# Starting the adjacency loads of the second token phase from GpSimd instead of the sync engine

### What does this kernel compute?

```python
x = x + _L0_gnn_ref(_layernorm(x), adj, ...)      # one head, mask = (adj == 0) * -1e9, three layer norms
x = x + _L0_ffn_ref(_layernorm(x), ...)           # the one best expert of 8 for each token
x = x + _L1_gnn_ref(_layernorm(x), adj, ...)      # four heads, below
x = x + _L1_ffn_ref(_layernorm(x), ...)           # the two best experts of 8

# _L1_gnn_ref
scores = jnp.einsum('bnhd,bmhd->bhnm', q, k) * scale
mask = (adj.astype(bool) | eye)[:, None, :, :]
scores = jnp.where(mask, scores, min_val)
out = jnp.einsum('bhnm,bmhd->bnhd', jax.nn.softmax(scores, axis=-1), v)
return jax.nn.relu(out @ Wo + bo)
```

### Which lines change?

In `gnn1` the adjacency of groups 0 and 1 is still loaded by the sync engine. From group 2 on, GpSimd begins the load of group g+2 right behind its `mask` of group g, once that mask is done. The load brings a pair of semaphores of its own (those that counted the `x_plus` chunks in `gnn0`), and `mask` waits on them. Sizes, buffers and the lists of stages stay.

```diff
+        adj_renewed = plus_made
...
             def wait_adj(self, eng, g):
-                eng.wait_ge(adj_loaded[g % ADJ_BUFS], 16 * nth_use(self.name, groups, ADJ_BUFS, g))
+                if self.name == "gnn1" and g >= ADJ_BUFS:
+                    eng.wait_ge(adj_renewed[g % ADJ_BUFS], 16 * (groups // PLUS // 2 + g // ADJ_BUFS))
+                else:
+                    eng.wait_ge(adj_loaded[g % ADJ_BUFS], 16 * nth_use(self.name, groups, ADJ_BUFS, g))
...
                 for g in range(groups):
                     load_x(p, g)
-                    if g >= ADJ_BUFS:
-                        load_adj(p, g)
...
+            def load_adj(p, g):
+                assert ADJ_BUFS == 2
+                p.wait(pool, "mask", g - ADJ_BUFS)
+                pool.dma_start(adj_in[g % ADJ_BUFS][:, :, :], adj_g[g]).then_inc(adj_renewed[g % ADJ_BUFS], 16)
...
                 for stage, g in order(name, "POOL", groups):
                     step(phases[name], stage, g)
+                    if name == "gnn1" and stage == "mask" and g + ADJ_BUFS < groups:
+                        load_adj(phases[name], g + ADJ_BUFS)
```

### Where does the old version spend its time?

One profiled execution on the slowest core, in us unless ns is written; L12 is line 12 of the kernel. 1 busy time (PEld: TensorE's weight loads), 2 busy tenths in 40 slices (PEclk: granted clock), 3 DMA queues, 4 the chain that ended last, 5 costly groups with the idle time before them and its releaser, 6 DMA issues.

```text
span 1602.5 us, 49971 instructions
## 1 busy us (share of the span) xinstructions
PE 1413.5 (88%) x12839; PEld 1153.9 (72%) x12901; DVE 1258.0 (79%) x6574; ACT 1247.7 (78%) x3999; POOL 1000.3 (62%) x1052
## 2 busy tenths in 40 slices
PE   6899999999974999999688888888888379999997
PEld 4677767777743999998465655556555179999997
DVE  6999999999883665555368888888877568888886
ACT  3899999999962565555498888888887169998886
POOL 5669899888783555544436666666665435555554
PEclk9999999999997999999899999999999689999999
DMA  9525653342102222222201112112110422222221
GB/s 213 157 86 154 175 148 117 103 133 62 37 29 57 72 71 72 69 72 64 68 28 60 59 61 73 51 58 60 60 60 23 69 58 69 70 71 67 65 71 29
DMA packets 160776, 125.01 MB, mean 78 GB/s; under 512 B 18453, under 2 KB 145218, under 8 KB 159478
## 3 DMA queue, kind: packets, MB, share of 16 engines
q1 hardware_dynamic: 138668, 77.66, 18.3%
q0 software_dynamic: 18624, 42.65, 8.7%
q10 hardware_dynamic: 3210, 1.50, 0.6%
HBM read 76.54 MB, written 55.80 MB: 83 GB/s over the span
## 4 chain that ended last, share of the span: by engine, by line
PE 61%; ACT 21%; issue 9%; DVE 5%; DMA 1%; POOL 1%; SPq 1%; another core or an unknown queue 0%; ACTq 0%; DVEq 0%; POOLq 0%
PE bank L903 16%; PE bank L917 16%; PE bank L722 6%; ACT prob L985 5%; PE bank L749 5%; PE bank L839 4%; ACT z_ln L1011 3%; ACT probT L956 3%; PE bank L780 2%; PE bank L889 2%; PE bank L732 2%; PE bank L849 2%; PE bank L775 2%; ACT kT L956 2%; ACT xnT L956 1%
## 5 line engine op out<-in xcount | busy, mean ns | idle before, releaser
L1066 ACT ACTIVATE z1T<-bank,cols 128x128 f32<-128x128 f32 x776 | 221.5, 368 | 118.1 <-PE bank L903 103.5
L664 POOL DMA_INDIRECT sorted_gnn<-y_out,slot x256 | 264.0, 1031 | 70.3 <-issue 53.5
L670 POOL DMA_INDIRECT out<-yb,x_res x155 | 158.5, 1023 | 164.9 <-issue 115.8
L670 POOL DMA_INDIRECT x<-yb,x_res x135 | 132.7, 983 | 142.2 <-issue 73.7
L641 POOL TENSOR_TENSOR rstd_ln<-ve_ln,half_neg 128x4 f32<-128x4 f32 x160 | 164.7, 1035 | 89.5 <-DVE ve_ln L1154 88.1
L917 PE MATMUL bank<-w_down,z1T 128*128 x1552 | 209.0, 278 | 5.6 <-ACT z1T L1066 5.4
L917 PEld LDWEIGHTS bank<-w_down,z1T 128*128 128x128 f32 x1552 | 191.0, 193 | 8.1 <-issue 7.6
L985 ACT ACTIVATE prob<-bank,far 128x128 f32<-128x128 f32 x512 | 183.6, 399 | 2.2 <-DVE far L1291 2.2
L1410 DVE SCALAR_TENSOR_TENSOR x_res<-down_b,x_res 128x128 f32<-128x128 f32 x445 | 154.4, 347 | 6.4 <-issue 2.5
L903 PE MATMUL bank<-sw,f_w 128*128 128x128 f32 x1080 | 144.5, 277 | 0.0
L1066 ACT ACTIVATE z2T<-bank,cols 128x128 f32<-128x128 f32 x384 | 109.5, 369 | 42.1 <-PE bank L903 35.2
(11 more groups left out here) (248 smaller groups left out, 3929.7 us busy)
## 6 DMA issues: line engine op xcount, KB each, us to landing
x_res<-sorted_gnn SPq DMA_DIRECT2D x290, 66.5 KB
adj_in<-in_adj SPq DMA_DIRECT2D x64, 256.0 KB
x_in<-in_x SPq DMA_DIRECT2D x32, 256.0 KB
x_plus<-lnf_b SPq DMA_DIRECT2D x8, 1024.0 KB
x_plus<-in_x POOLq DMA_DIRECT2D x8, 1024.0 KB
x_res<-x_plus SPq DMA_DIRECT2D x32, 256.0 KB
x_in<-x SPq DMA_DIRECT2D x32, 256.0 KB
sorted_gnn<-y_out,slot POOLq DMA_INDIRECT x256
```

Source lines behind the costliest of these rows:

```text
L664: pool.indirect_dma_start(sorted_rows[name], bass.IndirectOffsetOnAxis(slot[g % 2][:, t:t + 1], 0), y[:, t, :], None).then_inc(scattered[g ...
L670: pool.indirect_dma_start({"exp0": x2, "exp1": out_rows}[phase], bass.IndirectOffsetOnAxis(row_in[b % ROW_BUFS][:, TOKEN:TOKEN + 1].bitcas ...
L1066: last = act.activation(hb[b % 3][:, c, :], bank[2 + b % 3][:, c * P:(c + 1) * P], ACT.Gelu, bias=cols[:, bass.ds(at, 1)] if two else cols ...
```

### What were the times without the change?

| | |
|---|---|
| median of the timed runs | 1607.29 us |
| the profiled execution's own time | 1604.19 us |
| its span | 1602.5 us |
| TensorE (PE) busy | 1413.5 us, 88% |
| VectorE (DVE) busy | 1258.0 us, 79% |
| ScalarE (ACT) busy | 1247.7 us, 78% |
| GpSimd (POOL) busy | 1000.3 us, 62% |
| packets of the sync engine's DMA queue (q1) | 77.66 MB, 18.3% of 16 DMA engines |
| packets of GpSimd's DMA queue (q0) | 42.65 MB, 8.7% |
| from 1000 to 1100 us (in `gnn1`): PE, DVE, ACT, POOL busy | 85.26, 82.30, 86.69, 67.36 us |

### What was expected?

The prediction took a loop through TensorE, ScalarE and VectorE to bound the second token phase, not adjacency loads. Loop about 0 plus 0.7 us at the phase's start: 1607.3 + 0.7 = 1608.0 us, range 1603.5 to 1616.

### Faster or slower?

Change in run time: +0.20%.

The changed kernel takes 1610.8 us (median of 27 runs, 1605.21 to 1617.77), the kernel before 1607.13 us (27 runs, 1601.62 to 1611.14). The ratio is 1.0020, 95% interval 1.0011 to 1.0030: about 3.2 us slower, clear of noise and under 0.3%. The profiled execution took 1610.28 us, its span is 1608.5 us.

A forecast was written before the change was run, and what follows sets the result against it.

The forecast's parts named there:

- the step on the loop: Second token phase, steady loop: the added GpSimd issues cost about 0, absorbed by idle time and room behind it.
- no change that counts: Whole kernel: time within 0.3% of the kernel before, chance 0.73.
- The rival: Second token phase, from the experiments: loads' transfers in GpSimd's queue cost the time, about 3 us; no chance given.
- Earlier loads and fewer waits of the sync engine return nothing: Adjacency loads: an earlier start and fewer sync engine waits return next to nothing; masks waited once, for 0.4 us.
- An issue costs 1.2 us with its wait: GpSimd, second token phase: each of 30 issues takes 1.2 us, from a 0.96 us row plus the mask wait.
- The fear that it grows with the pieces of the load: Strongest way to slower: four pieces make an issue 3.8 us, kernel about 1620 us; slower by over 0.3%, chance 0.21.
- Two issues ahead of the first power cost 0.7 us: Start of second token phase: 2 x 1.2 us less 1.72 us idle time gives 0.7 us, once.
- Nothing follows from that delay: Start of second token phase: only the 0.7 us delay was counted, once, with no further loss.
- 2.4 us of room: Steady loop: the spread of the denominators ends 2.4 us before TensorE takes it.
- The 2.9 us of room behind the power: Steady loop: the layer norm's power ends 2.9 us before its VectorE reader starts, covering groups with shorter gaps.
- The gap of 1.37 us absorbs the issue: Steady loop: GpSimd idles 1.37 us between mask and power, so most groups absorb the 1.2 us issue.

### Why the range held and the step on the loop failed

The change made the kernel 0.20% slower, 3.2 us by the ratio, where 0.7 us were forecast and no change that counts. The time, 1610.8 us, lies in the forecast range. **Main cause:** GpSimd's own time for beginning the loads, 0.82 to 0.88 us and usually 0.29 us of waiting each. In most groups it fits the idle time before the layer norm's power. At the phase's start and at a few places of the loop it does not, and then all that GpSimd does next is late: the first power came 7.70 instead of 6.83 us after the last store of the expert phase, and four of 29 periods of the loop were longer, by 2.16 us together. The profiled executions are further apart than the medians, 6.0 us of span. Of these the phase's start (from the last store of the expert phase to the first residual) is 2.86 us, of which 0.87 us are the late power and 2.0 us a longer stretch at TensorE's lower clock; the loop is 2.07 us; what follows is 0.6 us shorter; and 1.64 us stand ahead of the phase, where all the kernels do the same and the ten traces are spread over 4.5 us. So 2.9 us, the power and the loop, are GpSimd's delay in this pair; that this is near the 3.2 us of the medians is in part chance.

The rival, that the loads' way through GpSimd's queue costs the time, does not fit: 26 of the 29 periods had a load in that queue and 25 of 29 agree, no mask waited for a load, and with the same 30 loads begun one instruction later in GpSimd's list, behind the power, the kernel took 1621.12 us on a chip where the changed kernel took 1608.7. A filler of the same length in the loop, with no load, was not tried.

- *Earlier loads and fewer waits of the sync engine return nothing.* Held. The masks had waited 0.4 us for loads in the whole kernel before; none of the 29 periods between the first 30 residuals became shorter by more than 0.1 us.
- *An issue costs 1.2 us with its wait.* Held in the loop: 0.88 + 0.29 = 1.17 us. It was luck in part, for the row it came from is no plain load but one that adds 1 MB to rows in memory. The fear that it grows with the pieces of the load did not come true: 0.82 to 0.88 us for four pieces of 512 bytes per partition, against 0.91 to 1.14 us for the eight 1 MB transfers of the first phase. The Trainium skill (Perfetto Trace Analysis, DMA Instruction — SWDGE (GPSIMD)) says that the profiler's end of such an instruction is the end of the making of descriptors, and not of the transfer. The trace of after agrees in so far as GpSimd starts its next mask 0.03 us behind the issue's end, and the first packets in GpSimd's queue there come 1.4 us after the issue's end (784.26 and 782.85 us); the mask that needs the load never waited for it.
- *Two issues ahead of the first power cost 0.7 us.* Right in kind and too small. The direct delay was 0.87 us (7.70 against 6.83 us after the last store), for the two issues with their gaps took 2.59 us and not 2.4. With the adjacency of groups 2 and 3 back on the sync engine the power came at 6.50 and 6.60 us. Two idle powers put in the same place, and no load moved, gave 7.50 us.
- *Nothing follows from that delay.* This was not in the sum, and in the profiled pair 2.0 us follow: TensorE, which had idled 11 to 12 us, began the phase at 1.2 GHz, and the upper level came back at the key product in before (about 792.1 us), at the scores in after (about 799.7 us). With twelve idle matmuls ahead of the phase the clock stayed at 2.4 GHz, and the changed kernel's start fell from 39.43 to 35.52 us. But the length of the slow stretch is not set by the delay alone: the changed kernel had a start of 37.77 us in another run, and with the adjacency of groups 2 and 3 begun by the sync engine, and so with the power on time, there was one of 38.41 us. The Trainium skill (TensorE: Matmul & The Clock Gate, Part 1: The HAM clock gate) says that the lower clock is the resting state, that work releases it, and that the cost varies from run to run of one kernel; these traces agree. The long stretch came in three of four traces with a late power and in one of four with the power on time; whether the delay makes it more frequent stays open. With only the two loads of the start begun by GpSimd the kernel took 3.7 us more on one chip, which is more than 0.87 us and fits such a rise but does not prove it.
- *In the steady loop the sum is about 0, since the spread of the denominators has 2.4 us of room.* **This step failed.** The forecast took the spread's room from TensorE's weight load that uses it, 2.4 us later. It left out what stands behind the spread in GpSimd's list, an indirect store, and that has hardly any room: in 258 of 260 groups of ten traces the next maximum on VectorE starts 0.40 to 0.69 us after that store ends. With every load begun behind the power instead of ahead of it, the powers were on time, and the spread (3.50 against 2.75 us after the residual) would still have been in time for its reader by the forecast's count; but the store ended at 4.67 instead of 3.95 us, the maximum started at 5.22 instead of 4.55, and the kernel took 1621.12 us, 1.04% more, about 0.67 us in most groups. The 2.9 us of room behind the power was of no use for the same reason. The group that was read is also no usual one: there the kernel before already had a late store and a period of 14.93 us, and the power's reader came 2.9 us after it where 2.2 us is usual.
- *The gap of 1.37 us absorbs the issue.* True of most groups: 25 of 29 periods agree within 0.1 us. But one group was read for all. One had a gap of 0.25 us and became 0.82 us longer. In another the issue waited 1.69 us with no releaser in the profile: 0.87 us longer, and 0.23 us in the next. In a third the issue waited 0.92 us: 0.24 us longer. Both other traces with all loads of the loop begun ahead of the power are longer at the same four places. With the start's loads back on the sync engine the 29 periods still took 414.00 us, against 412.27 and 412.33 us in the two traces with all loads on the sync engine, and the kernel was 0.15% slower (interval 0.02% to 0.28%).

On one chip the 28 loads of the loop cost nothing that could be measured (ratio 1.0003, up to 1.0016), and the two of the start 0.23%. How the loss splits between start and loop may thus differ from chip to chip; the intervals overlap, and the changed kernel itself was not timed on that chip. On two others it lost 0.20 and 0.22%. Why the maximum goes with the store the records do not show. Its scores are recorded at the same 3.4 us after the residual in both kernels, though the maximum that waits for them starts at 4.63 us in one and 5.22 us in the other (11th group of the kernel before and of the kernel with the loads behind the power). So here the matmul records hide the delay.

### What carries over to other kernels?

Before an instruction is put into an engine's idle gap, list that gap over all groups, not in one, and look at the phase's start by itself: the few short gaps set the price. Count the room of a late instruction not only up to its own reader but also for all that stands behind it in its engine's list, stores included: here a store with next to no room set the price. Matmul records can show room that is not there, so test it with a filler instruction of the same length. A load that nobody waits for gains nothing by an earlier start, and its issue costs the engine that begins it.

### What did the runs show of the hardware that was not expected?

- A plain load of 256 KB in 512-byte pieces holds GpSimd for 0.82 to 0.91 us, no longer than the transfers of 1 MB in longer pieces (0.91 to 1.14 us). With 30 loads moved, the sync engine's queue lost 15840 packets (528 for each load) and GpSimd's gained 2400 (80 for each).
- The maximum on VectorE that waits for TensorE's scores starts 0.40 to 0.69 us after the end of an indirect store on GpSimd in 258 of 260 groups, although the program has no wait between the two.
- At fixed places of GpSimd's list the issue waits longer than 0.29 us: 0.92, 0.52 and 1.69 us. All three traces with 30 loads begun by GpSimd ahead of the power have these waits in the same groups, and both traces with two loads fewer have them one group later. What they wait for is not in the profile.
- One kernel on two occasions got TensorE's upper clock back at different points of the same work; 1.7 us of its start hung on it (39.43 and 37.77 us).
